# Local attention of the L0 feed-forward layers: the value product with the operands exchanged, and the softmax division moved behind a transpose

**Profile.** One profiled execution on the slowest core, in us unless ns is written; L12 is line 12 of the kernel. 1 busy time (PEld: TensorE's weight loads), 2 busy tenths in 40 slices (PEclk: granted clock), 3 DMA queues, 4 the chain that ended last, 5 costly groups with the idle time before them and its releaser, 6 DMA issues. The chain is left out here.

```text
span 2156.2 us, 31922 instructions
## 1 busy us (share of the span) xinstructions
PE 1694.4 (79%) x9560; PEld 1268.2 (59%) x9561; DVE 1111.4 (52%) x2565; ACT 758.4 (35%) x1808; POOL 438.6 (20%) x451
## 2 busy tenths in 40 slices
PE   5965999999999999999997839629824479847990
PEld 4653666666666666666666629528713147636990
DVE  3335555556555655565554650157666856562212
ACT  1211544445444444444443213204426223312330
POOL 1012111111111221222211122241131500007005
PEclk9977999999999999999997559869957589958995
DMA  5001000000001000000000212151000000014114
GB/s 199 0 0 46 1 1 0 0 0 0 0 1 46 1 1 0 0 0 0 0 1 29 88 63 66 56 195 56 3 27 0 0 3 0 0 40 115 34 36 122
DMA packets 30065, 66.49 MB, mean 31 GB/s; under 512 B 6438, under 2 KB 21815, under 8 KB 28460
## 3 DMA queue, kind: packets, MB, share of 16 engines
q1 hardware_dynamic: 23900, 48.99, 6.3%
q0 software_dynamic: 6096, 16.65, 2.9%
HBM read 51.04 MB, written 14.59 MB: 30 GB/s over the span
## 5 line engine op out<-in xcount | busy, mean ns | idle before, releaser
L1052 PE MATMUL banks<-l_ffn_h2T,l_ffn_w 128*128 128x128 f32 (+1 forms) x1536 | 185.0, 279 | 32.2 <-ACT l_ffn_h2T L1166 32.2
L1052 PEld LDWEIGHTS banks<-l_ffn_h2T,l_ffn_w 128*128 128x128 f32 (+1 forms) x1536 | 173.8, 182 | 42.9 <-issue 39.0
L977 PE MATMUL banks<-l_ffn_in_wqkv,l_ffn_hT 128*128 128x512 f32 x384 | 197.2, 611 | 1.9 <-issue 1.1
L1146 ACT ACTIVATE l_ffn_work<-banks,l_ffn_att_bias,l_ffn_att_scale 128x256 f32<-128x256 f32 x256 | 140.6, 568 | 51.8 <-DVE l_ffn_att_bias L1287 51.8
L942 POOL TENSOR_TENSOR l_ffn_rstd<-l_ffn_ve,neg_half 128x1 f32<-128x1 f32 x32 | 17.8, 557 | 658.2 <-DVE l_ffn_ve L1315 658.2
L1015 PEld LDWEIGHTS banks<-l_ffn_vv,l_ffn_pT 128*128 128x128 f32 x1024 | 119.3, 195 | 33.3 <-ACT l_ffn_pT L1155 29.6
L999 PE MATMUL banks<-l_ffn_kT,l_ffn_qT 128*128 128x512 f32 x256 | 132.8, 601 | 0.0
L1015 PE MATMUL banks<-l_ffn_vv,l_ffn_pT 128*128 128x64 f32 x1024 | 122.7, 279 | 8.8 <-DVE l_ffn_pT L1293 5.1
L1286 DVE TENSOR_REDUCE l_ffn_att_top<-banks 128x2 f32<-128x512 f32 x128 | 88.5, 692 | 62.3 <-PE banks L999 62.3
L256 POOL TENSOR_TENSOR rstd<-mean_var,neg_half 128x1 f32 (+1 forms) x80 | 46.0, 576 | 346.9 <-DVE mean_var L249 346.7
L1176 ACT ACTIVATE l_ffn_gate<-banks,l_ffn_layer_cols 128x128 f32<-128x128 f32 x192 | 59.8, 362 | 136.5 <-PE banks L1052 136.5
(11 more groups left out here) (377 smaller groups left out, 3700.8 us busy)
## 6 DMA issues: line engine op xcount, KB each, us to landing
l_ffn_in_w<-in_L_w SPq DMA_DIRECT2D x2, 4096.0 KB, 20.2
l_experts_y_rows<-l_experts_y SPq DMA_DIRECT2D x63, 128.0 KB, 1.7
l_ffn_in_down<-in_L_down SPq DMA_DIRECT2D x1, 4096.0 KB, 13.0
l_experts_c_rows<-l_route_c_all SPq DMA_DIRECT2D x2, 2048.0 KB, 8.5
l_ffn_in_wqkv<-in_L_wqkv SPq DMA_DIRECT2D x1, 3072.0 KB, 12.8
l_ffn_w<-in_L_w SPq DMA_DIRECT2D x2, 1364.0 KB, 7.0
x_res<-in_x SPq DMA_DIRECT2D x4, 512.0 KB, 5.5
l_ffn_rot<-in_rotary SPq DMA_DIRECT2D x2, 1024.0 KB, 4.8
```

The lines of the kernel that those rows point to most:

```text
L977: mm = pe.matmul(ps[:, m.bank + 1 + n, :], hT[:, m.b, m.odd, ch, 1 - ch:P + 1 - ch], wqkv[:, bass.ds(m.layer, 1), ch, n * INNER:(n + 1) * ...
L1052: mm = pe.matmul(ps[0:FW[j], m.bank + j // 2, to:to + P], w1[:, ch, at:at + FW[j]], h2T[:, ch, m.b, :], start=(j % 2, n, ch) == (0, 0, 0), ...
L1146: ex = nc.scalar.activation(work[:, m.b, slot, :], ps[:, m.bank + slot // 2, (slot % 2) * 2 * P:(slot % 2 + 1) * 2 * P], ACT.Exp, bias=bia ...
```

**Timings so far.**

| what | value |
|---|---|
| time, median of 3 runs | 2155.83 us (2154.03 to 2156.53) |
| profiled execution, span (the times that are listed are those of the three runs) | 2156.2 us |
| PE busy in the whole span | 1694.4 us (79%) |
| DVE, ACT, POOL busy in the whole span | 1111.4, 758.4, 438.6 us |
| PE busy from 180 to 640 us, inside the block | 427.88 of 460 us, granted clock 0.98 |
| PE busy from 640 to 1170 us | 491.82 of 530 us, granted clock 0.98 |
| PE busy from 829.52 to 860.80 us | 28.87 of 31.28 us, granted clock 1.00 |
| POOL busy in the same stretch | 5.81 of 31.28 us |

**Reference program.**

```python
sim = jnp.einsum('bhwid,bhwjd->bhwij', bq, bk)
sim = jnp.where(mask, -jnp.finfo(sim.dtype).max, sim)
attn = jax.nn.softmax(sim, axis=-1)              # exp(sim - max) / den
out = jnp.einsum('bhwij,bhwjd->bhwid', attn, bv)
...
x = x + o @ wo                                   # o: heads side by side, 512 wide
h = shift_token(x)
...                                              # layer norm, w1, gelu gate, w2
x = x + h @ w2 + b2
```

**Patch.**

`mixed` exchanges its operands. Before, a head's transposed probabilities (128 columns) were the weights and its values (64 columns) were streamed, so the output had tokens on the partitions. Now the values (64 columns) are the weights and the probabilities (128 columns) are streamed; the output has a head's 64 dimensions on the partitions. Even heads write partitions 0 to 63, odd heads 64 to 127, and successive matmuls alternate between the two. The output is already what `attention_out` takes, so `mix_transposed` goes.

The division by the softmax denominator then needs 1/den along the free axis. DVE takes the reciprocals at the head of the step, GpSimd spreads the 8 columns to 512 (`widened`), PE transposes these (`mixed`, first loop), ACT copies them to SBUF (`copy_rdenT`), and the DVE multiplication that was there before (`mix`) takes them as its second operand and writes `oT`. The wait for the DVE copies of the probabilities comes after the first two of four head pairs. `oT` is one buffer, not two.

```diff
-        o = sb("o", [P, BATCH, INNER])
-        oT = sb("oT", [P, BATCH, 4, P])
+        rden_wide = sb("rden_wide", [P, INNER])
+        rdenT = sb("rdenT", [P, 4, P])
+        oT = sb("oT", [P, 4, P])
...
+                def widened(m):
+                    p.wait_ge(s.rden_ready.sem, s.rden_ready.at(m.turn, m.k))
+                    p.wait_ge(s.mixT_psum.sem, s.mixT_psum.at(m.turn, m.k - 1))
+                    p.tensor_tensor(rden_wide[:].rearrange("p (h x) -> p h x", x=DH), rden[:, m.b, :].unsqueeze(2).broadcast_to((P, HEADS, DH)),
+                                    e.ones[:, 0:1].unsqueeze(2).broadcast_to((P, HEADS, DH)), ALU.mult).then_inc(s.rden_wide.sem, 1)
+
                 def step(now, new, after):
+                    widened(now)
...
                 def mixed(m):
+                    pe.wait_ge(s.rden_wide.sem, s.rden_wide.at(m.turn, m.k))
                     pe.wait_ge(s.pT_act.sem, s.pT_act.at(m.turn, 2 * m.k))
-                    pe.wait_ge(s.pT_dve.sem, s.pT_dve.at(m.turn, 2 * m.k))
-                    for h in range(HEADS):
+                    for j in range(4):
+                        mm = pe.transpose(ps[:, m.bank + 1, j * P:(j + 1) * P], rden_wide[:, j * P:(j + 1) * P], e.ident[:])
+                    mm.then_inc(s.mixT_psum.sem, 1)
+                    for j in range(4):
+                        if j == 2:
+                            pe.wait_ge(s.pT_dve.sem, s.pT_dve.at(m.turn, 2 * m.k))
                         for c in range(2):
-                            mm = pe.matmul(ps[:, m.bank, h * DH:(h + 1) * DH], pT[:, m.b, 2 * h + c, :],
-                                           vv[:, m.b, c, h * DH:(h + 1) * DH], start=(h, c) == (0, 0), stop=c == 1,
-                                           skip_group_check=True)
+                            for n in range(2):
+                                h = 2 * j + n
+                                mm = pe.matmul(ps[n * DH:(n + 1) * DH, m.bank, j * P:(j + 1) * P], vv[:, m.b, c, h * DH:(h + 1) * DH],
+                                               pT[:, m.b, 2 * h + c, :], start=(j, c) == (0, 0), stop=c == 1, skip_group_check=True)
                     mm.then_inc(s.mixed_psum.sem, 1)
 
-                def mix_transposed(m):
+                def attention_out(m):
                     pe.wait_ge(s.mix_ready.sem, s.mix_ready.at(m.turn, m.k))
                     for j in range(4):
-                        mm = pe.transpose(ps[:, m.bank + 1, j * P:(j + 1) * P], o[:, m.b, j * P:(j + 1) * P], e.ident[:])
-                    mm.then_inc(s.mixT_psum.sem, 1)
-
-                def attention_out(m):
-                    pe.wait_ge(s.mixT_ready.sem, s.mixT_ready.at(m.turn, m.k))
-                    for j in range(4):
-                        mm = pe.matmul(ps[:, m.bank + 2, 0:D], oT[:, m.b, j, :],
+                        mm = pe.matmul(ps[:, m.bank + 2, 0:D], oT[:, j, :],
                                        wo[:, bass.ds(m.layer, 1), j, :].rearrange("p l n -> p (l n)"), start=j == 0, stop=j == 3)
                     mm.then_inc(s.out_psum.sem, 1)
...
                     mixed(now)
                     if new:
                         qkv(new, 0, (1,))
-                    mix_transposed(now)
                     if new:
                         qkv(new, 1, (0,))
                     attention_out(now)
...
-                def copy_oT(m):
+                def copy_rdenT(m):
                     a.wait_ge(s.mixT_psum.sem, s.mixT_psum.at(m.turn, m.k))
-                    a.wait_ge(s.out_psum.sem, s.out_psum.at(m.turn, m.k - 2))
-                    nc.scalar.copy(flat(oT[:, m.b, :, :]), ps[:, m.bank + 1, :]).then_inc(s.mixT_ready.sem, 1)
+                    a.wait_ge(s.mix_ready.sem, s.mix_ready.at(m.turn, m.k - 1))
+                    nc.scalar.copy(flat(rdenT[:]), ps[:, m.bank + 1, :]).then_inc(s.mixT_ready.sem, 1)
...
+                def reciprocals(m):
+                    v.wait_ge(s.probs_ready.sem, s.probs_ready.at(m.turn, 4 * m.k))
+                    v.wait_ge(s.rden_wide.sem, s.rden_wide.at(m.turn, m.k - 2))
+                    v.reciprocal(rden[:, m.b, :], den[:, m.b, :]).then_inc(s.rden_ready.sem, 1)
+
                 def mix(m):
-                    v.wait_ge(s.probs_ready.sem, s.probs_ready.at(m.turn, 4 * m.k))
-                    dve.link(v.reciprocal(rden[:, m.b, :], den[:, m.b, :]))
+                    v.wait_ge(s.mixT_ready.sem, s.mixT_ready.at(m.turn, m.k))
                     v.wait_ge(s.mixed_psum.sem, s.mixed_psum.at(m.turn, m.k))
-                    v.wait_ge(s.mixT_psum.sem, s.mixT_psum.at(m.turn, m.k - 2))
-                    v.tensor_tensor(o[:, m.b, :].rearrange("p (h x) -> p h x", x=DH), ps[:, m.bank, :].rearrange("p (h x) -> p h x", x=DH),
-                                    rden[:, m.b, :].unsqueeze(2).broadcast_to((P, HEADS, DH)), ALU.mult).then_inc(s.mix_ready.sem, 1)
+                    v.wait_ge(s.out_psum.sem, s.out_psum.at(m.turn, m.k - 1))
+                    v.tensor_tensor(flat(oT[:]), ps[:, m.bank, :], flat(rdenT[:]), ALU.mult).then_inc(s.mix_ready.sem, 1)
...
                 def step(now, new, after):
+                    reciprocals(now)
                     copy_pT(now)
                     mix(now)
```

More of the change, by code:

```diff
@@ L116, in __init__ @@
         self.mixed_psum = new("mixed_psum")
+        self.rden_ready = new("rden_ready")
+        self.rden_wide = new("rden_wide")
         self.y1_ready = new("y1_ready")
@@ L852, in l0_ffn @@
         four = (s.ys_ready, s.yT_psum, s.hT_ready, s.qk_psum, s.v_psum, s.sq_ready, s.v_ready, s.ss_ready, s.norm_ready, s.q_norm_ready,
-                s.rot_ready, s.qkT_psum, s.qT_ready, s.kT_ready, s.mixed_psum, s.mix_ready, s.mixT_psum,
+                s.rot_ready, s.qkT_psum, s.qT_ready, s.kT_ready, s.rden_ready, s.rden_wide, s.mixed_psum, s.mix_ready, s.mixT_psum,
                 s.mixT_ready, s.out_psum, s.y1_ready, s.shift_psum, s.shift_var, s.shift_rstd, s.h2_ready, s.h2T_psum,
@@ L1194, in step @@
                     copy_pT(now)
-                    copy_oT(now)
+                    copy_rdenT(now)
                     load_table(ACT.Gelu)
```

**Effect.** Run time went down by 3.2%.

The changed kernel takes 2085.47 us (median of 4 runs, 2085.01 to 2088.98) against 2155.18 us for the kernel before (median of 4): a ratio of 0.9682, 95% interval 0.9668 to 0.9695, or 69.7 us less.

A forecast was written before the change was run, and what follows sets the result against it. PE's queue before the output projection was taken to set the pace. Terms were 40 to 58 us from overlapping value passes and 6 to 10 us from the moved division; how they gave 2108 us is not stated; range 2085 to 2156.

The forecast's parts named there:

- the terms that the prediction wrote down: Ahead of the output projection: 40 to 58 us from partly overlapped value passes, 6 to 10 us from an earlier output projection.
- the two column halves of the PE array work side by side: Value product: passes on the two halves overlap, 1.9 us replacing 3.76 us if side by side; overlap given 6 in 10.
- halves that overlap in part: Value product: passes partly overlapped, estimated to save 1.2 to 1.8 us a step, 40 to 58 us in all.
- the moved division: Transposes go ahead of the product, division hides behind two half projections: output projection 0.2 to 0.3 us earlier, 6 to 10 us.
- the case without overlap: Value product: if passes stay serial, nothing changes there; overlap had 6 in 10.
- The discount for partial overlap: Value product: 1.2 to 1.8 us saved a step was estimated, although side by side 1.9 us would replace 3.76 us.
- complete overlap: Value product: passes on the two column halves run side by side, so 16 x 119 ns = 1.9 us replace 3.76 us.
- The narrow weights: Value product, rival written before the follow-up runs: 64-column weights alone make a pass quick, product staying 1.9 us; no chance given.
- the transposes would start just when the half projection lets PE go: Ahead of the value product: transposes start at about 847.8 to 848.1, when the half projection (846.91 plus 1.02) ends.
- the price of the spread: GpSimd, ahead of the transposes: spreading 1/den to 512 columns costs 1.0 to 1.4 us.
- One worry: Value product: loads of half-width weights no longer hide behind the other half's pass; 1 us more a step gives 2188 us.
- The other: Ahead of the transposes: GpSimd's product comes later; 1 us more a step would give 2188 us.

**Why the prediction was right, and where its sum fell short.**

The forecast was 2108 us with a range of 2085 to 2156; 2085.47 us was measured, against 2155.18 us for the kernel before. The direction and the mechanism were right, the gain was 22 us larger than forecast. The time lies half a microsecond inside the range, and that is luck: the terms that the prediction wrote down add up to 68 us of gain at most, and 69.7 us was measured.

**The main cause: the two column halves of the PE array work side by side.** In the changed kernel successive products alternate between output partitions 0 to 63 and 64 to 127, the two column halves, and the 32 passes of the value product start 59 ns apart (1.89 us for all). With every pass on the same half (which leaves out the odd heads' result), and the order, the width of the weights and the number of accumulation regions kept, they start 114 ns apart (3.64 us), and the kernel's ratio to the one before goes from 0.968 back to 0.992. In the trace the passes of the changed kernel start in pairs, one pair every 0.10 to 0.11 us, and on one half they start singly at that pace. The prediction said that this decides, and gave it 6 in 10. The Trainium skill, "TensorEngine Tiling (Array Packing)", section "Performance Considerations", names this exchange of operands with two column tiles, and its section "Overview" gives up to twice the speed; this case's trace agrees, with 3.64 / 1.89 = 1.93.

**What was mis-sized: the sum, more than its main term.** For halves that overlap in part the prediction gave 1.2 to 1.8 us saved a step, 40 to 58 us in all, and for the moved division 6 to 10 us: together 46 to 68 us. By starts the product went from 3.59 to 1.89 us, 1.70 us a step or 54 us in 32 steps. That lies in the range, near its upper end, since the overlap is all but complete. The forecast of 2108 us is a gain of 48 us, near the lower end of the sum; the prediction does not say how it came from the terms, and weighing in the case without overlap would explain it. The discount for partial overlap had no row to stand on: for complete overlap the prediction had 16 x 119 ns = 1.9 us, which is what was measured. It also took the product before at its modelled length, 3.76 us or 117 ns a pass; by the start of the next matmul it was 3.59 us or 112 ns, so that complete overlap was worth 1.70 and not 1.86 us.

**The narrow weights are not the cause.** Before the run it was open whether a pass with 64 columns of weights is quick by itself. With all 16 matmuls of one half ahead of all 16 of the other, the product took 3.26 us. It was a little under the serial 3.64 us because the passes overlap where the two blocks meet, where a piece of 0.5 us held 10 passes and its neighbours 8.

**The moved division: forecast 0.2 to 0.3 us a step, measured 0.37 us in an ordinary step.** The four transposes that stood between the product and the output projection now stand ahead of the product, on 1/den, so that the division hides behind two half projections. With all passes on one half such a step was 29.63 us against 29.95 us before, with a product 0.05 us longer. Four of the 32 steps end with PE standing still for about a microsecond ahead of the next product, in either kernel, and there the move is worth nothing: a step of 31.14 us became one of 29.47, 1.67 us less, and the product alone is 1.70. It comes to about 10 us in all, the upper end of what was forecast. The forecast that the transposes would start just when the half projection lets PE go was right, and so was the price of the spread: 1.04 us where 1.0 to 1.4 was estimated. Behind the product the division takes 0.69 us under the two half projections, and PE does not wait for it.

**The ways to slower that were named were not taken, but one is near.** One worry was that loads of half-width weights would no longer hide; with all passes on one half they kept 114 ns a pass against 112 ns before, so the loads cost nothing that shows. The other was that GpSimd's spread of 1/den from 8 to 512 columns comes too late. With the spread done twice PE waited 0.97 us in an ordinary step and the kernel took 2120.93 us beside 2159.59 us for the one before, about 30 us more than the change alone. The spread has no slack, and in three of the four steps just named PE already waits 1.16 to 1.27 us for it, where the kernel before waited 0.94 to 1.05 us for a DVE copy.

**What the forecast left out: 4.4 to 4.7 us of clock.** In two profiles of the kernel before, the granted clock falls from 1.00 to between 0.55 and 0.59 for some 12 us at the turn between the layers, and the product there takes 6.3 to 6.4 us; in two profiles of the changed kernel, and in those of its four variants (the order of the halves changed twice, all passes on one half, the spread done twice), there is no such fall. A longer product is not enough to bring the fall about, since the kernel with all passes on one half kept its clock there too. In both kernels PE had stood still twice just before, for 0.64 to 0.67 us and for 1.2 us. Such a stop does not settle it alone: with the spread done twice the clock fell after one stop of 2.13 us, and after two others of 2.21 and 2.24 us the product kept its usual 1.90 us. What in the kernel before tips the clock was not found, and the reason stays open.

The sum: 54 us of overlap, 10 us of division and 4.4 to 4.7 us of clock make about 69 us, against 69.7 us measured. It cannot be closed more exactly: from the start of the last product to the end, two profiles of the same changed kernel differ by 4.1 us (1002.5 and 1006.6 us).

**What to carry to other kernels.**

Where one operand of many small products has 64 columns, try it as the weights, and send successive products to the lower and the upper half of the output partitions: here, with f32 operands and 128 columns streamed, this took about half the time (1.89 us against 3.64 on one half); other types and shapes were not run. The halves may change after every second matmul (1.95 us), but not once in the middle (3.26 us). If that turns the output the way the next product wants it, a transpose and a copy leave the path as well, provided that the per-row factor which is then needed along the free axis is ready in time: here GpSimd's spread of it just makes it. When a forecast hangs on one such yes or no, give the sum of each case by itself, say which of them the forecast is, and leave out a discount that no row supports.

**What the runs showed that was not expected.**

- The two halves need not strictly alternate. Blocks of two passes on a half give 59 ns a pass, blocks of four 61 ns (1.95 us / 32), and two blocks of sixteen 102 ns (3.26 us / 32), against 114 ns without a second half. The saving at the single meeting of the two large blocks, 3.64 - 3.26 = 0.38 us, is a little over three passes of 114 ns. That PE reaches ahead by about so many passes is an estimate from this one number; how it does so is not shown.
- The 128-column weights of the kernel before and the 64-column weights on one half give nearly the same pace, 112 ns (3.59 us / 32) and 114 ns, although the first stream 64 columns and the second 128: here exchanging the operands gains nothing without the second half.
- A fall of the clock can come back at the same place in each profile of one kernel and be gone with a change that does not aim at it: 6.31 and 6.40 us for the product at the layers' turn in two profiles of the kernel before, 1.97 us in both of the changed one.
